# A factorization machine on one core: the weights' load as five strided transfers instead of one

## The edit

The one transfer of the weights becomes five, issued one after the other on the same queue, each with the rows `at`, `at + step`, ... (16, 16, 32, 32 and 32 rows). All five count up the same semaphore, and VectorE waits for all. If each engine is given an equal run of a transfer's rows, in order, engine n has the rows 8n to 8n + 7 in both forms.

```diff
+WEIGHT_ROWS = [(0, 8), (4, 8), (1, 4), (2, 4), (3, 4)]
...
-            sp.dma_start(scratch[:, 0:ROWS * COLS], w_all).then_inc(s_w, 16)
+            for at, step in WEIGHT_ROWS:
+                sp.dma_start(scratch[at::step, 0:ROWS * COLS], w_all[at::step, :]).then_inc(s_w, 16)
             first = QCOLS + LOADS[0][2] * BATCH
             sp.dma_start(x_first[:, 0:first], x_all[:, 0:first]).then_inc(s_x[0], 16)
...
-            dve.wait_ge(s_w, 16)
+            dve.wait_ge(s_w, 16 * len(WEIGHT_ROWS))
```

## The program it belongs to

```python
mask = (x > 0).astype(emb_w.dtype)              # 1024 x 20000
ev = mask @ emb_w                               # 1024 x 16
sum_sq = mask @ jnp.sum(emb_w * emb_w, axis=1)
second = 0.5 * (jnp.sum(ev * ev, axis=-1) - sum_sq)
return g_bias + mask @ bias_w + second[:, None]
```

## Where the time went without the edit

| What | Value |
|---|---|
| Time, median of 3 runs | 200.89 us (200.86 to 201.07) |
| Profiled execution: its time, its span | 200.86 us, 199.5 us |
| PE, PEld, DVE busy | 35%, 29%, 54% of the span |
| DMA queue of SyncE | 2,592 packets, 83.30 MB, 97.1% of 16 engines' span |
| Mean rate over the span | 418 GB/s |
| Weights' transfer | 1,343 KB, 6.0 us from issue to landing |
| x_first's transfer | 7,296 KB, 22.7 us from issue to landing |

### One profiled run, no edit

How to read it: one execution, slowest core, us unless ns; L and a number is a source line. 1 busy time by engine, 2 the same in 40 slices (tenths; PEclk the granted TensorE clock), 3 DMA queues, 4 the chain that set the end, 5 groups by cost and what they waited for, 6 DMA issues and landing times.

```text
span 199.5 us, 2977 instructions
## 1 busy us (share of the span) xinstructions
PE 68.9 (35%) x1264; PEld 58.1 (29%) x1264; DVE 107.1 (54%) x93; POOL 0.4 (0%) x5
## 2 busy tenths in 40 slices
PE   0000165007501750273037303720471057027474
PEld 0000154006401640263026202620461046026463
DVE  0699594039504940592069107910890098059696
POOL 0000000000000000000000000000000000000000
DMA  6998999999999999999999999999999999899991
GB/s 222 475 515 374 397 434 447 460 434 486 460 434 420 420 420 420 420 420 420 420 420 434 460 448 434 486 447 434 420 434 420 394 425 483 379 414 420 401 401 47
DMA packets 2593, 83.31 MB, mean 418 GB/s; under 512 B 416, under 2 KB 672, under 8 KB 928
## 3 DMA queue, kind: packets, MB, share of 16 engines
q1 hardware_dynamic: 2592, 83.30, 97.1%
HBM read 83.30 MB, written 0.00 MB: 418 GB/s over the span
## 4 chain that ended last, share of the span: by engine, by line
DMA 82%; DVE 15%; PE 1%; SPq 1%; issue 0%
DMA x_ring<-x_all 82%; DVE masks L121 15%; PE acc L170 1%; SPq L89 0%; DVE sums L157 0%; SPq L87 0%; SPq L98 0%; DVE sums L162 0%; DVE y L164 0%
## 5 line engine op out<-in xcount | busy, mean ns | idle before, releaser
L170 PE MATMUL acc<-weights,masks 128*128 (+1 forms) x1240 | 67.5, 222 | 104.1 <-DVE masks L121 104.1
L121 DVE TENSOR_SCALAR masks<-x_ring 128x2048 bf16<-128x2048 int32 (+1 forms) x51 | 58.5, 1214 | 60.0 <-DMA x_ring<-x_all 59.8
L170 PEld LDWEIGHTS acc<-weights,masks 128*128 128x128 bf16 x1240 | 57.1, 120 | 114.6 <-issue 114.0
L121 DVE TENSOR_SCALAR masks<-x_first 128x2048 bf16<-128x2048 int32 x27 | 31.2, 1224 | 21.9 <-DMA x_first<-x_all 21.9
L181 PE MATMUL acc<-weights,ones 1*128 1x51 bf16 x8 | 0.5, 217 | 22.0 <-DVE weights L132 22.0
L181 PEld LDWEIGHTS acc<-weights,ones 1*128 1x128 bf16 x8 | 0.4, 114 | 22.0 <-DVE weights L132 22.0
L125 DVE TENSOR_TENSOR x_ring<-x_ring 128x2528 f32<-128x2528 f32 x1 | 2.8, 2793 | 6.7 <-DMA x_ring<-w_all 6.7
L130 DVE TENSOR_TENSOR x_ring<-x_ring,weights 128x2686 f32<-128x2686 f32 x1 | 3.0, 2957 | 0.0
L132 DVE TENSOR_TENSOR weights<-x_ring,weights 128x2686 bf16<-128x2686 f32 x1 | 3.0, 2957 | 0.0
L126 DVE TENSOR_REDUCE emb_sq<-x_ring 128x158 f32<-128x2528 f32 x1 | 2.8, 2786 | 0.0
L131 DVE CAST weights<-x_ring 128x2686 bf16<-128x2686 f32 x1 | 1.6, 1565 | 0.0
(11 more groups left out here) (5 smaller groups left out, 0.6 us busy)
## 6 DMA issues: line engine op xcount, KB each, us to landing
x_first<-x_all SPq DMA_DIRECT2D x1, 7296.0 KB, 22.7
x_ring<-x_all SPq DMA_DIRECT2D x1, 7168.0 KB, 46.4
x_first<-x_all SPq DMA_DIRECT2D x1, 4096.0 KB, 36.7
x_ring<-x_all SPq DMA_DIRECT2D x1, 2048.0 KB, 22.3
x_ring<-w_all SPq DMA_DIRECT2D x1, 1343.0 KB, 6.0
x_ring<-x_all SPq DMA_DIRECT2D x1, 1024.0 KB, 24.4
x_ring<-x_all SPq DMA_DIRECT2D x1, 512.0 KB, 25.2
x_ring<-x_all SPq DMA_DIRECT2D x1, 256.0 KB, 25.4
```

Of the source, the lines that this page charges most:

```text
L121: return nc.vector.tensor_scalar(masks[m][:, cols], x, 0.0, None, ALU.is_gt)
L170: last = nc.tensor.matmul(acc[:, j, 0:PARTS * COLS], mask[:, j * P:(j + 1) * P], w, start=False, stop=stop)
```

## Forecast, written ahead of the run

The prediction took SyncE's stream of transfers, 83.30 MB at 418 GB/s, to bound the kernel. A gain at the start, estimated at 0.1 to 0.3 us, gave 200.89 - 0.15 = 200.75 us, range 200.2 to 201.3.

## Timing with the edit

Slower: a run takes 1.0% more time than it did.

| | Before | After |
|---|---|---|
| Time, median of 6 runs | 200.88 us (200.69 to 201.07) | 203.11 us (202.09 to 203.47) |
| Ratio after / before | | 1.0105, 95% interval 1.0089 to 1.012 |
| Profiled execution: time, span | 200.86 us, 199.5 us | 202.72 us, 201.4 us |
| SyncE's queue, share of 16 engines' span | 97.1% | 96.7% |
| Weights' landing seen by VectorE | 6.73 us | 8.75 us |

The kernel is 2.23 us slower by the medians. The profiled execution shows 1.9 us of it (201.4 - 199.5).

What follows compares the result with a forecast made beforehand.

Steps and rivals of the forecast that it cites:

- The stream of transfers sets the end: On SyncE's queue: 83.30 MB at 418 GB/s must pass; time moves only if the stream starts at another moment or runs dry.
- VectorE's preparation: On VectorE before x_first: preparation ends 2 us before x_first lands at 24.00 us, so a weights' shift under 2 us moves nothing.
- the weights' 1.375 MB at 418 GB/s last 3.3 us ... and the engines should not run dry.: At the stream's start: weights last from 1.6 to 4.9 us, x_first can move from about 3.75 us, about 1.1 us slack.
- The start: At the first traffic: 16-row issues hand each engine one row at once, so late engines start earlier, winning 0.1 to 0.3 us.
- 0.43 us was assumed: On SyncE ahead of x_first: each of four added issues costs about 0.43 us, so x_first is issued near 2.9 us.
- The rival that was named: At the start: small pieces feed engines too slowly; stream starts 1.7 us later, 202.6 us; chance of slower by over 0.2%: 0.14.

## Afterwards

### Why the prediction was wrong

Forecast were 200.75 us and no real change; measured were 203.11 us, 2.23 us more than before.

- **What held.** The stream of transfers sets the end, and the same bytes have to pass, so only its start counts. x_first and the long landing behind it were both 2.2 us late, and that is the whole loss. VectorE's preparation, which follows the weights, stayed off the path: it still waited 2.18 us for x_first.
- **The step that failed: "the weights' 1.375 MB at 418 GB/s last 3.3 us ... and the engines should not run dry."** It took the mean rate of the span, made by transfers of all 128 rows, for transfers of 16 and 32 rows. In the kernel after, 183 GB/s passed between 3 and 4 us, in packets half as fast as before (13.6 and 26.2 GB/s for a busy engine). The engines did run dry too: from 5.5 to 6.5 us they were busy 0.68 of the time. The weights landed at 8.75 us in place of 6.73 us. Of the profiled 1.9 us about 1.0 us are packets that took longer (194.8 us of each engine's span in place of 193.7 us) and 0.9 us time without packets. The 3.3 us were too short for the kernel before as well: by 5 us only 1.13 of the 1.375 MB had been begun.
- **The start went the other way.** A few tenths were to be won by engines that start at once. The sixteen engines did start close together, all before 2.5 us, but the first packet came at 2.11 us, where before it came at 1.73 us. Each of the five issues took 0.57 to 0.60 us, where 0.43 us was assumed.
- **The rival that was named had about the size, but of its mechanism at most the holes.** It was a stream in which each issue opens a hole and which the four added issues delay, 202.6 us. Holes were there, as a part of the 0.9 us without packets; the delay was not. With one whole transfer of the weights and four tiny stepped transfers behind it, x_first was issued at 4.06 us, later than in the kernel after, and the kernel took only 0.29 us more than before.

**The main cause that the runs show is which rows a transfer brings together; it goes with about half of the 2.23 us.** With the weights in two transfers of 64 rows each, contiguous halves cost 3.03 us and every-second-row halves 0.41 us; the number, the bytes and the length of the rows are the same. With the contiguous halves the engines were busy at 215 GB/s, with the stepped ones at 419. With smaller pieces the full rate is lost in places: three pieces of 64, 32 and 32 stepped rows (steps 2, 4 and 4) cost 1.35 us. There the first piece of step 4 still passed at about the full rate (408 GB/s from 4 to 5 us), and about where the second passed, from 5 to 6 us, the rate fell to 204 GB/s: rows took 0.78 us in place of 0.40, and the engines were busy 0.76 of the time. So it is not the step alone. Three pieces of the same sizes cut by columns, so that each is written to all partitions, cost 0.14 us, nothing measurable.

The Trainium skill, page "SBUF — State Buffer", section "Door 1: The DMA port swizzle (why `[64,N]` ≈ `[32,N]`)", gives a mechanism for this: transfers enter SBUF through 16 ports, a partition's number decides its port, and partitions 0 to 63 reach only 8 of them. The trace agrees: 215 GB/s with contiguous halves, about half of the 419 GB/s. By the page's formula the rows of a step of 8 reach 8 ports as well, while the rows of a step of 4 reach all 16. The slow rows of step 4 would then need two engines on one port at a time; no trace here shows which engine wrote which row, so this part is not shown. The runs do not tell the writing into SBUF from the reading of DRAM either: rows that are neighbours in the one are neighbours in the other. Nor is it shown that each engine kept the rows it has in the one transfer, which the change presumed.

**The rest is the cutting itself.** Five pieces by columns, in which the rows of each reach all partitions, cost 1.14 us. So of the 2.23 us about half goes with the row pattern at the same count (2.23 - 1.14 = 1.1 us, with whatever the later first packet has in it), and about half could come from five small transfers. By the profile's line on the queue the packets of that kernel took 0.971 x 200.7 = 194.9 us of each engine's span, 1.2 us more than before, so there too the packets took longer. Shorter rows (1.3 and 2.7 KB in place of 10.7 KB), which the change does not have, are an estimated 0.3 us of it (437 ns in place of 404 for each of an engine's eight rows); the cause of the rest stays open. Five contiguous pieces, with rows of full length, cost 3.66 us.

The late first packet stays unexplained. It came with slow issues (0.54 to 0.60 us) in the kernel after, in the three stepped pieces, in the stepped halves, and also in the contiguous halves, so steps alone are not its cause. One profile of each kernel does not tell whether it belongs to the kernel or to the execution.

### What to carry to other kernels

Before a transfer is cut by rows, ask which partitions will be written at the same moment: a piece can keep all DMA engines busy and still pass half the bytes (here 215 GB/s with the engines busy all the time). One transfer of all 128 partitions was the fastest form here; three pieces cut by columns cost nothing measurable, five cost 1.14 us. A mean rate read off transfers of 128 rows need not hold for other row patterns. Where the queue is the limit of the whole kernel, as here, the time that a small first transfer loses is not caught up.

### What the runs showed of the hardware that was not expected

- With equal counts and bytes, two transfers of 64 neighbouring rows moved 215 GB/s and two of every second row 419 GB/s, with the engines as busy in both. DMA share alone does not show such a loss; GB/s divided by the share does (12.7 and 26.5 GB/s for a busy engine).
- A piece of 32 rows of step 4 passed at about the full rate (408 GB/s), and about where the next one of the same step and size passed, in the same execution, the rate was half of it (204 GB/s).
- An issue by SyncE near the start took 0.37 to 0.43 us in some of the kernels and 0.54 to 0.60 us in others, the unchanged issue of x_first among them (0.43 us before, 0.58 us after).
- An issue of x_first at 4.06 us in place of 1.17 us, with the weights' one transfer in flight, moved its landing only from 24.00 to 24.17 us.
